# Neighbouring nodes on a partition in a fused graph network and mixture of experts

**Profile.** The page is one execution under the profiler, slowest core; times in us unless marked ns, Lnnn a source line. Parts: engine busy times, 40 slices in busy tenths (PEclk is TensorE's granted clock), DMA queues, the critical chain, the costliest instruction groups (busy, mean ns, idle before and its releaser), DMA issues.

```text
span 900.4 us, 15988 instructions
## 1 busy us (share of the span) xinstructions
PE 822.0 (91%) x4642; PEld 675.3 (75%) x4642; DVE 743.9 (83%) x2309; ACT 546.7 (61%) x1096; POOL 502.5 (56%) x498
## 2 busy tenths in 40 slices
PE   6988999999999999999999999949979999995873
PEld 4666787787788787788778778739979999995321
DVE  5889989899899898988988988976856777774697
ACT  5666676685675676676677566635434544454584
POOL 3355327435535643723832742753777777676596
PEclk9999999999999999999999999979998999998897
DMA  9414201300300200210210100112344333320873
GB/s 299 118 53 144 86 1 34 109 1 28 115 0 22 96 26 13 83 48 7 86 50 2 39 10 1 33 45 76 90 110 113 108 108 104 89 68 23 233 218 105
DMA packets 77214, 67.39 MB, mean 75 GB/s; under 512 B 8834, under 2 KB 63022, under 8 KB 77133
## 3 DMA queue, kind: packets, MB, share of 16 engines
q1 hardware_dynamic: 68272, 49.39, 19.4%
q0 software_dynamic: 8704, 16.93, 5.3%
q10 hardware_dynamic: 156, 0.07, 0.0%
HBM read 44.07 MB, written 23.28 MB: 75 GB/s over the span
## 4 chain that ended last, share of the span: by engine, by line
PE 47%; POOL 19%; DVE 14%; issue 10%; SPq 3%; ACT 3%; DMA 2%; POOLq 0%; ACTq 0%; DVEq 0%
POOL dispatched L471 12%; PE bank L551 6%; PE bank L553 5%; PE bank L552 5%; POOL halves L455 5%; PE bank L770 4%; PE bank L578 4%; PE bank L581 3%; PE bank L734 3%; DVE d_sb L1153 2%; PE bank L722 2%; DVE norm L1257 2%; PE bank L598 2%; SPq L344 2%; PE bank L742 2%
## 5 line engine op out<-in xcount | busy, mean ns | idle before, releaser
L455 POOL TENSOR_TENSOR halves<-h,halves 128x512 fp32r<-128x512 f32 x80 | 103.4, 1292 | 245.3 <-ACT halves L794 244.9
L471 POOL DMA_INDIRECT dispatched<-payload,slots x128 | 135.9, 1062 | 35.0 <-issue 34.7
L846 ACT ACTIVATE r_sb<-bank,bias_rz 128x512 f32<-128x512 f32 x80 | 54.8, 684 | 131.7 <-PE bank L553 131.7
L902 ACT ACTIVATE adj_raw<-bank 128x512 f32<-128x512 f32 x72 | 43.0, 597 | 106.2 <-PE bank L725 103.4
L551 PE MATMUL bank<-halves,w_hh_hi 128*128 128x512 f32 x240 | 95.6, 398 | 9.6 <-POOL halves L455 9.6
L794 ACT ACTIVATE halves<-bank 128x256 fp32r<-128x256 f32 (+1 forms) x188 | 93.0, 516 | 8.6 <-PE bank L742 7.5
L553 PE MATMUL bank<-halves,w_hh_hi 128*128 128x512 f32 x240 | 95.0, 396 | 0.0
L552 PE MATMUL bank<-halves,w_hh_lo 128*128 128x512 f32 x240 | 94.8, 395 | 0.0
L578 PE MATMUL bank<-edges_all,halves 128*128 128x512 f32 x320 | 89.7, 402 | 0.0
L862 ACT ACTIVATE n_sb<-t_sb,cols 128x256 f32<-128x256 f32 x160 | 72.6, 502 | 24.9 <-DVE t_sb L1148 24.3
L581 PE MATMUL bank<-edges_all,halves 128*128 128x512 f32 x320 | 87.1, 394 | 0.2 <-DVE halves L1143 0.2
(11 more groups left out here) (211 smaller groups left out, 2420.4 us busy)
## 6 DMA issues: line engine op xcount, KB each, us to landing
adj_raw<-in_adj SPq DMA_DIRECT2D x16, 1024.0 KB, 5.2
edges_all<-result SPq DMA_DIRECT2D x32, 256.0 KB, 3.3
adj_raw<-dispatched SPq DMA_DIRECT2D x120, 65.0 KB, 2.0
payload<-in_L_ffn_w SPq DMA_DIRECT2D x8, 512.0 KB, 4.0
out_x<-adj_raw SPq DMA_DIRECT2D x16, 256.0 KB, 2.2
dispatched<-payload,slots POOLq DMA_INDIRECT x128, 2.4
h<-dispatched SPq DMA_DIRECT2D x24, 65.0 KB, 2.0
dispatched<-pad SPq DMA_DIRECT2D x17, 65.0 KB
```

What stands on the lines that cost most here:

```text
L455: pool.tensor_tensor(h_lo[s], h[s][:, :], h_hi[s].bitcast(FP32), ALU.subtract).then_inc(h_lo_ready, 1)
L471: pool.indirect_dma_start(out=dispatched[:, :], out_offset=bass.IndirectOffsetOnAxis(ap=slots[s][:, c * K + k:c * K + k + 1], axis=0), in_ ...
```

**Starting point.**

- median of 3 runs: 902.85 us (901.8 to 904.93)
- profiled execution, its own time: 902.54 us
- its span in the profile: 900.4 us
- TensorE matmul (PE) busy: 822.0 us, 91%
- VectorE (DVE) busy: 743.9 us, 83%
- ScalarE (ACT) busy: 546.7 us, 61%
- GpSimd (POOL) busy: 502.5 us, 56%
- 200 to 600 us: PE, DVE, POOL busy: 384.39, 358.60, 205.69 us of 400
- edges, 30 instructions: shortest, median, longest: 679, 685, 1217 ns
- adjacency load of 1,024 KB, issue to landing: 5.2 us
- load of a graph's results, 256 KB, issue to landing: 3.3 us
- store of a graph's output, 256 KB, issue to landing: 2.2 us
- DMA packets: 77,214, of which 63,022 under 2 KB (8,834 of these under 512 B)
- last loop: VectorE `norm` of L1257, x16: 16.7 us, 1042 ns mean

**Task.**

```python
# x (16, 512, 128), adj (16, 512, 512), nodemask (16, 512)
def gnn(x, adj, mask, weight, w_ih, w_hh, b_ih, b_hh):
    A = (adj != 0).astype(x.dtype)
    h = x
    for l in range(5):
        m = jnp.einsum('bnd,de->bne', h, weight[l])
        agg = jnp.einsum('bij,bid->bjd', A, m)
        h = _gru_cell(agg, h, w_ih, w_hh, b_ih, b_hh)
    return h * mask[..., None]

def ffn(x):                      # 16 experts, the best 2 of each token
    topk_vals, topk_idx = jax.lax.top_k(x @ gate_w + gate_b, 2)
    topk_w = jax.nn.softmax(topk_vals, axis=-1)
    # relu(x w1[e] + b1[e]) w2[e] + b2[e] for the chosen e, weighted sum moe
    return layernorm(x + moe) * gamma + beta

x = x + gnn(layernorm(x), adj, nodemask, ...)
x = x + ffn(layernorm(x))
```

**Change tried.** Before, partition p holds the nodes p, 128 + p, 256 + p and 384 + p of a graph; after it, the nodes 4p to 4p + 3. Node loads, result loads and output stores then move 2 KB runs of DRAM to or from a partition instead of four of 512 B, and an adjacency load moves one run of 8 KB instead of four of 2 KB. Columns of the adjacency matrix have to come in the same order as the node chunks, so the edges instruction now reads its input at a step of four elements and writes it without gaps. The mask comes in 16 rows of 2 KB and is transposed in four small steps, and the indices of the destinations follow the new order.

```diff
-            x_rows = x.rearrange("b (c p) d -> p (b c) d", p=P)
-            sp.dma_start(x1[:, 0:S * C, :], x_rows[:, 0:S * C, :]).then_inc(loaded_x0, 16)
+            x_rows = x.rearrange("b (p c) d -> p b (c d)", p=P)
+            x1_rows = x1[:, :, :].rearrange("p (b c) d -> p b (c d)", c=C)
+            sp.dma_start(x1_rows[:, 0:S, :], x_rows[:, 0:S, :]).then_inc(loaded_x0, 16)
...
-                sp.dma_start(adj_raw[s][:, :, :], adj[s].rearrange("(c p) j -> p c j", p=P)).then_inc(loaded_adj[s], 16)
+                sp.dma_start(adj_raw[s][:, :, :], adj[s].rearrange("(p c) j -> p c j", p=P)).then_inc(loaded_adj[s], 16)
...
-            sp.dma_start(x1[:, S * C:, :], x_rows[:, S * C:, :]).then_inc(loaded_x, 16)
+            sp.dma_start(x1_rows[:, S:, :], x_rows[:, S:, :]).then_inc(loaded_x, 16)
...
-                        sp.dma_start(dst.rearrange("p (c d) -> p c d", c=C), result_rows[k][:, bass.ds((b + 3) * C, C), :]).then_inc(loaded_y[q], 16)
+                        sp.dma_start(dst, result_rows[k, b + 3]).then_inc(loaded_y[q], 16)
...
-                    sp.dma_start(out_rows[:, bass.ds((b - 2) * C, C), :], final[q]).then_inc(final_stored[q], 16)
+                    sp.dma_start(out_rows[b - 2], final[q].rearrange("p c d -> p (c d)")).then_inc(final_stored[q], 16)
...
-            pool.iota(dest[:, :, :], [[P, B * C], [T, K]], base=0, channel_multiplier=1).then_inc(consts_set, 1)
+            pool.iota(dest[:, :, :].rearrange("p (b c) k -> p b c k", c=C), [[N, B], [1, C], [T, K]], base=0, channel_multiplier=C).then_inc(consts_set, 1)
...
-            pe.transpose(ps_agg[:, 0:nrow], rows[:, :], ident[0:nrow, 0:nrow]).then_inc(w_transposed, 1)
+            pe.transpose(ps_agg[:, 0:2 * 3], rows[:, :], ident[0:2 * 3, 0:2 * 3])
+            for c in range(C):
+                at = 2 * 3 + c * B
+                last = pe.transpose(ps_agg[:, at:at + B], mask_rows.rearrange("b (p c) -> b c p", c=C)[:, c, :], ident[0:B, 0:B])
+            last.then_inc(w_transposed, 1)
...
-                return v.tensor_scalar(edges[s][:, chunks, :], adj_raw[s][:, chunks, :], 0.0, None, ALU.not_equal)
+                return v.tensor_scalar(edges[s][:, chunks, :].rearrange("p c (k n) -> p c k n", k=C),
+                                       adj_raw[s][:, chunks, :].rearrange("p c (n k) -> p c k n", k=C), 0.0, None, ALU.not_equal)
```

More of the change, by code:

```diff
@@ L72, in build @@
         pad = sb("pad", [P, ROW])
-        rows = sb("rows", [2 * 3 + B * C, P])
+        rows = sb("rows", [2 * 3, P])
         cols = sb("cols", [P, 2 * 3 + B * C])
@@ L167, in build @@
         norm3 = [sb(f"norm3{q}", [P, C, 2]) for q in range(RING)]
+        mask_rows = h[1][0:B, :]
         weight_raw = [r_sb[:, l * D:(l + 1) * D] for l in range(4)] + [z_sb[:, 0:D]]
@@ L358, in _ @@
                     sp.wait_ge(edges_ready[s], g)
-                    sp.dma_start(adj_raw[s][:, :, :], adj[bass.ds(g * S + s, 1), :, :].rearrange("b (c p) j -> p (b c) j", p=P)).then_inc(loaded_adj[s], 16)
+                    sp.dma_start(adj_raw[s][:, :, :], adj[bass.ds(g * S + s, 1), :, :].rearrange("b (p c) j -> p (b c) j", p=P)).then_inc(loaded_adj[s], 16)
             def pad_regions(first):
@@ L396, in _ @@
                 sp.wait_ge(res_sent[u], PAIRS // SLOTS * 2 * 16)
-            result_rows = result.rearrange("(k m p) d -> k p m d", k=K, p=P)
-            out_rows = out.rearrange("b (c p) d -> p (b c) d", p=P)
+            result_rows = result.rearrange("(k b p c) d -> k b p (c d)", k=K, b=B, c=C)
+            out_rows = out.rearrange("b (p c) d -> b p (c d)", c=C)
             def move(b):
@@ L559, in _ @@
             pe.wait_ge(loaded_rows, 48)
-            nrow = 2 * 3 + B * C
-            pe.transpose(ps_agg[:, 0:nrow], rows[:, :], ident[0:nrow, 0:nrow]).then_inc(w_transposed, 1)
+            pe.transpose(ps_agg[:, 0:2 * 3], rows[:, :], ident[0:2 * 3, 0:2 * 3])
[3 more added lines that the diff above has]
+            last.then_inc(w_transposed, 1)
             pe.wait_ge(loaded_weights, 64)
@@ L797, in _ @@
             act.dma_start(rows[3:6, :], b_hh.rearrange("(g f) -> g f", f=D)).then_inc(loaded_rows, 16)
-            act.dma_start(rows[6:6 + B * C, :], nodemask.rearrange("b (c p) -> (b c) p", p=P)).then_inc(loaded_rows, 16)
+            act.dma_start(mask_rows, nodemask).then_inc(loaded_rows, 16)
             def prepared(g, s, i):
@@ L990, in post_x1 @@
                     b = i * C + c
-                    last = v.scalar_tensor_tensor(x1[:, bass.ds(b, 1), :], ps_t[:, c * P:(c + 1) * P], cols[:, bass.ds(6 + b, 1)],
+                    mask = 2 * 3 + c * B + i
+                    last = v.scalar_tensor_tensor(x1[:, bass.ds(b, 1), :], ps_t[:, c * P:(c + 1) * P], cols[:, mask:mask + 1],
                                                   x1[:, bass.ds(b, 1), :], ALU.mult, ALU.add)
```

**Estimate beforehand.** The prediction took TensorE as the graph steps' limit (384 of 400 us busy, VectorE 359), with transfers awaited only at both ends. Its terms, -2.2 us and +2.1 us, gave 902.7 us, range 896 to 909.

**Outcome.** Slower: a run takes 1.4% more time than it did.

| | before | after |
|---|---|---|
| median | 903.44 us (901.8 to 904.93) | 916.81 us (911.46 to 918.33) |
| profiled execution, own time | 902.54 us | 916.17 us |
| span | 900.4 us | 912.8 us |
| DMA packets | 77,214 | 51,821 |
| edges of 128x1024, shortest and median of all 30 | 679, 685 ns | 1075, 1138 ns |

The change made the kernel slower: 1.0138 times the time before, 95% interval 1.0092 to 1.0183. Both had four runs in this comparison. 916.81 us lies above the forecast's range of 896 to 909.

What follows compares the result with a forecast made beforehand.

Steps and rivals of the forecast that it cites:

- The price of the read: Graph steps: 28 edges instructions of 0.68 us take 1.0 to 1.4, about +0.5 us each, 14 us of VectorE time.
- Most falls into slack: Graph steps: most of the 14 us falls into slack; 0.3 us counted for each of seven groups, 2.1 us.
- the prediction feared for the VectorE instruction behind it: Graph steps: after the edges instruction at 304.61 the next VectorE instruction starts without idle time, so it may be delayed.
- the sum: Whole kernel: -2.2 us from transfers plus 2.1 us from edges instructions, nearly nothing: 902.7 us.
- The savings: Both kernel ends: first node wait 0.5 us, constants 0.7, last loop's first results 0.8, last store 0.2; about 2.2 us.
- the last loop isn't paced by its transfers: Last loop, after its first results: paced by VectorE's 1.0 us norm and the GpSimd work beside it, not transfers.
- The strongest way to the other side: Graph steps: all four edges instructions push the recurrence, half of 14 us or more reaches TensorE, about 908 us; slower 0.31.

**Why the prediction was wrong.**

The forecast was 902.7 us, range 896 to 909: 2.2 us saved by shorter transfers, 2.1 us lost by a slower instruction on VectorE. Measured were 916.81 us.

**The main cause.** VectorE's edges instruction, which makes the graph's edges from the adjacency matrix, now reads at a step of four elements. With that alone put into the kernel before (its columns then stand in another order than its nodes), the time went from 902.46 to 915.61 us, as with the whole change (903.44 to 916.81); with the whole change but that, it was 902.25. A 128x1024 instruction takes 1.14 us in the median instead of 0.69. In the profiled execution the graph stage lost 13.9 us: 8.0 are waits that this puts on the path, and 6.1 are falls of TensorE's clock after some of the waits, less 0.25 that it gained at its start.

**The price of the read was right.** The prediction put the instruction at 1.0 to 1.4 us; it takes 1.07 to 1.16 in most places, and 1.9 where it begins beside a GpSimd instruction (1.15 before). Over the 28 instructions that is 0.49 us more each, 13.6 us in all, where 0.5 and 14 us had been forecast. From 128x1024 to 128x2048 it grows from 1.07 to 2.02 us, 0.93 ns for each further element of a partition, where the contiguous read grew from 0.68 to 1.22, 0.53 ns: 1.8 times. The Trainium skill ("Vector Engine (DVE) Microarchitecture Reference", 5.2 Measured stream behaviour on trn2) says that an SBUF port keeps its full rate only for runs of at least two adjacent 4-byte words, and gives 1.73 instead of 1.05 ns per column for a two-source operation of which one source hops 4 KiB at every element. The trace agrees in kind. The factor of 1.8 is near the 1.6 of those two figures, which are for another operation and a longer step.

**"Most falls into slack" was the step that failed.** The prediction let most of the 14 us of longer edges instructions fall into idle time of VectorE, for which it gave no row, and counted 0.3 us for each of seven groups, 2.1 us. The waits alone came to 8.0 us. Of the four instructions of a group only the fourth falls into slack: VectorE was idle for 1.99 us behind it, and for 1.59 with the first and the fourth alone changed. One by one, by the delays of the steps in the traces, they cost: the first 0.41 us at a group's end (2.5 us in all, measured with the first and the fourth alone), the second 0.42 (2.9 in all, alone), the third 0.42 (2.5 in all, alone, without the fall of the clock that came on top at one of its six group ends), the fourth nothing. The sum, 7.9 us, is what the changed kernel's steps lose by waits, 8.0. Before, VectorE was idle for 41 of 400 us, but not there: around the edges its instructions follow each other almost without a gap, and what stands next in line is part of the recurrence that TensorE waits for.

**The first and the third go through GpSimd.** Of the third, the prediction feared for the VectorE instruction behind it. With the third alone changed, this one does start 0.44 us later, 1.23 instead of 0.79 us behind the start of the step's sigmoid of `r`, but TensorE's last aggregation of the step stays on time (3.14 instead of 3.12 us behind it). What counts is that the third instruction holds up the indirect DMA that GpSimd issues beside it: 2.17 us before, 2.62 with the third instruction alone changed. GpSimd then begins later with its low part of the hidden state, which already set the end of TensorE's 1.60 us wait at each group's end; the wait became 2.00. The first lengthens such a DMA too (1.61 us instead of 1.18). GpSimd's subtraction then comes later and holds up the second edges instruction: with the first and the fourth alone changed the second took 1.50 us instead of 1.15 with its old read, and that is most of what the first costs. With the first and the second both reading at a step the second took 1.9. The Trainium skill ("GPSIMD Engine Reference", 1. Specifications) says that GpSimd shares its SBUF interfaces with VectorE and contends with VectorE instructions in a two-port mode or with two SBUF inputs. The trace agrees that the two engines hold each other up: the third instruction grew by 0.44 us and the DMA beside it by 0.45. In which mode the edges instruction ran, no run here shows.

**TensorE's clock was not in the sum at all.** Before, TensorE was idle for 1.6 us at the end of each of the first seven groups, and the granted clock stayed at 2.4 GHz through all of that. With idle times of 2.0 us it fell to 1.2 GHz for 3.4 us after some of them: four times in the profile of the changed kernel, at 1.2 to 1.6 us each in the step itself and up to 0.3 in the next, 6.1 us in all. Two group ends of the same execution with the same idle time and no fall lost 0.43 and 0.45 us instead of 1.66 to 1.99. That the idle time brings the falls is shown: with twelve extra transposes inside each of these waits the idle times were 0.7 us, no fall was left, all delays by waits remained, and the ratio to the kernel before went from 1.0138 (1.0092 to 1.0183) to 1.0057 (1.0040 to 1.0074). Each of the 11 falls at a group's end began 0.2 to 1.5 us after the idle time was over. Over the profiles, no idle time of 1.62 us or less at a group's end was followed by a fall (28 of them), and 11 of 27 between 1.8 and 2.05 us were. The number of falls seems to differ from run to run. Of the changed kernel's four runs, three at a mean granted clock of 0.968 or 0.969 took 916.17 to 918.33 us and one at 0.974 took 911.46; the kernel with these transposes ran at 0.975 to 0.977 and took 907.54 to 909.74. Where the clock fell is seen in the profiled executions only.

**The savings were mostly right in place and small in size.** The prediction took 2.2 us for shorter transfers. VectorE's first wait shrank from 4.9 to 4.5 us (0.5 had been counted), a wait of 0.7 us for constants went (as counted), the first results were there 0.2 us sooner after issue (0.8 had been counted), and a store landed in 2.0 instead of 2.2 us (as counted). With everything changed but the read the ratio was 0.9993 (0.9981 to 1.0004), at most 1.7 us gained and perhaps nothing. That the last loop isn't paced by its transfers held: its turns are 3.6 us long before and after.

**The strongest way to the other side** was named: a recurrence pushed by all four instructions, 908 us. That is the right mechanism, for three of the four; its price in waits (8.0 us) is near what was named (half of 14 us), and the clock's falls came on top of it.

**What stays open.** The experts and the last loop gave back 1.5 us in the profile of the changed kernel, and the kernel with the twelve extra transposes in each wait is 5.3 us slower than the one before in the median where its graph steps lose 8.5; neither is explained. Why 2 us of idle time bring a fall at one group's end and not at the next wasn't tried.

**What to carry to other kernels.**

Price a rearranged access by the engine that reads it at every turn, not by the transfer that it shortens: here a quarter of the packets for three kinds of transfers gave nothing measurable, and half a microsecond on each of 28 VectorE instructions cost 13. A share of busy time of 90% is no slack where the instruction stands between two steps of a recurrence; ask for each instance what stands next on its engine, and what the engine beside it is doing. And where TensorE's idle time at one place grows, look at the granted clock just behind it: here 0.4 us more of waiting was followed, at some group ends, by 1.5 us more at the lower clock.

**What the runs showed of the hardware.**

- VectorE's compare of float32 in SBUF took 0.53 ns for each further element of a partition with a contiguous read and 0.93 ns with a read at a step of four elements (16 bytes), from 1024 to 2048 elements.
- An indirect DMA's issue on GpSimd took 2.62 instead of 2.17 us while a VectorE compare beside it took 1.12 instead of 0.68 us. The other way round, a compare that began with 0.6 us of a GpSimd subtraction still ahead took 1.15 us contiguous and 1.58 at a step; with 0.94 us ahead it took 1.50 and 1.92. Alone they took 0.68 and 1.08.
- TensorE's clock fell to half for 3.4 us after 11 of 27 idle times between 1.8 and 2.05 us, and after none of 28 of 1.62 us or less, with TensorE all but fully busy on both sides.
